# Placing the gates and the head inputs of a mixture of experts by DMAs between SBUF rows

## The diff under test

The 0/1 matrices and their products are gone. The gates stay in full float32 (no high and low part); the last step of the choice writes each of them twice, and a transpose puts them on 128 rows. A DMA then takes 16 of these rows and writes each to 8 neighbouring partitions: 16 such DMAs a block, of 256 KB each, into a ring of 4 gate buffers instead of 2. The head inputs go from `h_hi` and `h_lo` by 8 DMAs a block, each writing 64 partitions of 2 KB, and the rows of the up weights are reordered to match. All these DMAs are issued by SyncE in one order, with the stores of the output among them.

```diff
-    place_t = over("ctx_t", "place_t", [P, 2, HP, P], F32R)
-    place_g = over("ctx_t", "place_g", [P, HG1, EG, P], F32R)
+    gated1 = over("ctx_t", "gated1", [P, 2, BLOCK])
...
-    gate_t = over("values", "gate_t", [P, 2, 2, BLOCK], F32R)
-    place_raw = nc.alloc_sbuf_tensor_at("D_place_raw", [P, 2, 2 * HP * P], F32, offset=before.home["values"])
-    parts = over("values", "parts", [P, BT, 2, 2, HG1 * E1], F32R)
+    gate_t = over("values", "gate_t", [P, 2, 2, BLOCK])
+    twice = over("values", "twice", [P, BT, 2, HG1 * E1 * 2])
...
-    gate = over("keys", "gate", [P, 2, 2, BLOCK], skip=KEYS_HALF)
+    gate = over("keys", "gate", [P, GRING, 2, BLOCK], skip=KEYS_HALF)
...
-    PREPARE = {2: ("turn", 0), 3: ("project", 0), 6: ("logit", 0), 7: ("place_up", 0), 10: ("place_up", 1),
-               14: ("place_up", 2), 18: ("place_up", 3), 26: ("turn_gate", 0), 30: ("turn_gate", 1)}
+    PREPARE = {2: ("turn", 0), 3: ("project", 0), 6: ("logit", 0), 26: ("turn_gate", 0), 28: ("turn_gate", 1)}
     NPREP = len(PREPARE)
-    GATES = {4 * v + s: ("place_gate", (v, s)) for v in range(QUADS) for s in range(2)}
-    NGATE = len(GATES)
-    EXP_AT, SPLIT_AT = 6, 25
+    EXP_AT = 6
+    HEAD_DMAS = 2 * HP
...
+    def place_heads(sp, k):
+
+        sp.wait_ge(s_heads, k + 1)
+        wait(sp, s_up, UNITS * (k - 1))
+        for hp in range(HP):
+            for low, part in enumerate((h_hi, h_lo)):
+                sp.dma_start(up_in[low::2, k % 2, hp, :].bitcast(F32),
+                             part[32 * hp:32 * hp + 32, :].bitcast(F32).unsqueeze(1).to_broadcast(
+                                 [32, 2, BLOCK])).then_inc(s_up_in[k % 2], 16)
+
+    def place_gate(sp, k, v):
+
+        if v % (QUADS // 2) == 0:
+            sp.wait_ge(s_job_done, jobs_before(k) - 1 + v // (QUADS // 2))
+        wait(sp, s_read, QUADS * k + v - GRING + 1)
+        for s in range(2):
+            half, h = divmod(v // EG * 2 + s, HG1)
+            row = h * 2 * E1 + v % EG * E1
+            sp.dma_start(gate[:, v % GRING, s, :],
+                         gate_t[row:row + E1, k % 2, half, :].unsqueeze(1).to_broadcast(
+                             [E1, HD1 // 2, BLOCK])).then_inc(s_gate[v % GRING], 16)
+
+    def store(sp, k):
         out_rows = io["out"].rearrange("(t p) d -> p t d", p=P)
-        with sp.Fori(0, BLOCKS) as k:
-            sp.wait_ge(s_x4, k + 1)
-            sp.dma_start(out_rows[:, bass.ds(k * BT, BT), :],
-                         x_sb[:, bass.ds(k * BT, BT), :]).then_inc(s_out, 16)
+        sp.wait_ge(s_x4, k + 1)
+        sp.dma_start(out_rows[:, k * BT:(k + 1) * BT, :], x_sb[:, k * BT:(k + 1) * BT, :]).then_inc(s_out, 16)
+
+    def move(sp, sums_of_last):
+        place_heads(sp, 0)
+        sp.wait_ge(before.s_score, before.exps)
+        for v in range(2):
+            place_gate(sp, 0, v)
+        sums_of_last()
+        for k in range(BLOCKS):
+            for v in range(2 if k == 0 else 0, GRING):
+                place_gate(sp, k, v)
+            if k + 1 < BLOCKS:
+                place_heads(sp, k + 1)
+            place_gate(sp, k, GRING)
+            if k > 0:
+                store(sp, k - 1)
+            for v in range(GRING + 1, QUADS):
+                place_gate(sp, k, v)
+        store(sp, BLOCKS - 1)
         sp.wait_ge(s_out, 16 * BLOCKS)
...
-            elif kind == "place_up":
-                pe.wait_ge(s_heads, p + 1)
-                T.matmul(ps_p[:], place_t[:, 0, arg, :], h_hi[:], start=True, stop=False)
-                m = T.matmul(ps_p[:], place_t[:, 1, arg, :], h_lo[:], start=False, stop=True)
...
-            elif kind == "turn_gate":
-                pe.wait_ge(s_parts, p + 1)
+            else:
+                pe.wait_ge(s_chosen, p + 1)
                 for i in range(BT):
                     m = T.transpose(ps_p[:, i * P:(i + 1) * P],
-                                    parts[:, i, arg].rearrange("p a e -> p (a e)").bitcast(F32), ident[:])
-            else:
-                v, s = arg
-                half, h = divmod(v // EG * 2 + s, HG1)
-                m = T.matmul(ps_p[:], place_g[:, h, v % EG, :], gate_t[:, parity, half, :],
-                             start=True, stop=True)
+                                    twice[:, i, arg, :], ident[:])
             m.then_inc(s_job, 1)
 
...
+            if u == 0:
+                pe.wait_ge(s_up_in[parity], 16 * HEAD_DMAS * (k // 2 + 1))
...
-            elif kind == "place_up":
-                done = V.tensor_copy(up_in[:, parity, arg, :], ps_p[:])
...
-            elif kind == "turn_gate":
-                done = V.tensor_copy(gate_t[:, parity, arg, :], ps_p[:])
             else:
-                v, s = arg
-                wait(dve, s_read, QUADS * p + v - 1)
-                done = V.tensor_copy(gate[:, v % 2, s, :], ps_p[:])
+                done = V.tensor_copy(gate_t[:, p % 2, arg, :], ps_p[:])
             done.then_inc(s_job_done, 1)
...
-        def split_gates(p, n):
-
-            wait(dve, s_job, n)
-            chain.settle()
-            w = weight[:].rearrange("p (t q h) e -> p t q (h e)", t=BT, q=2)
-            chain.step(V.tensor_copy(parts[:, :, :, 0, :], w))
-            V.tensor_tensor(parts[:, :, :, 1, :], w, parts[:, :, :, 0, :].bitcast(F32),
-                            ALU.subtract).then_inc(s_parts, 1)
...
-                ins = V.tensor_tensor(weight[:], weight[:], chosen[:, 0], ALU.mult)
+                both = [P, CHOICES[1] * E1, 2]
+                V.tensor_tensor(twice[:].rearrange("p t q (c a) -> p (t q c) a", a=2),
+                                weight[:].rearrange("p c e -> p (c e)").unsqueeze(2).to_broadcast(both),
+                                chosen[:, 0].rearrange("p c e -> p (c e)").unsqueeze(2).to_broadcast(both),
+                                ALU.mult).then_inc(s_chosen, 1)
+                return
...
+            dve.wait_ge(s_gate[v % GRING], 16 * 2 * (QUADS // GRING * k + v // GRING + 1))
...
-            V.scalar_tensor_tensor(to, ps_e[:], b_down[:, v % EG:v % EG + 1], gate[:, v % 2],
+            V.scalar_tensor_tensor(to, ps_e[:], b_down[:, v % EG:v % EG + 1], gate[:, v % GRING],
...
-        EXPERTS_AT = {4: 0, 5: 1, 6: 2, 7: 3, 8: 4, 9: 5, 11: 6, 22: 7, 23: 8}
+        EXPERTS_AT = {4: 0, 5: 1, 6: 2, 22: 3, 23: 4}
...
-            w_up[s, product, :, s] = w1.transpose(2, 0, 1, 3)
+            w_up[s, :, product, s] = w1.transpose(2, 0, 1, 3)
```

More of the change, by code:

```diff
@@ L1187 @@
     ps_e: object
+    s_score: object
     s_exp: object
@@ L1198 @@
     load_over_values: object
-    store: object
+    move: object
     on_tensor: object
@@ L1230 @@
     choose: object
-    split_gates: object
     split_weights: object
-    round_places: object
     all_blocks: object
@@ L1254, in head_experts @@
     EG = 2
+    GRING = 4
     QUADS = HP * EG
@@ L1277, in head_experts @@
     assert taken["k_t", 0] <= before.home["k_lo"] + CTX * 4 - before.home["k_t"]
-    gate_t = over("values", "gate_t", [P, 2, 2, BLOCK], F32R)
-    place_raw = nc.alloc_sbuf_tensor_at("D_place_raw", [P, 2, 2 * HP * P], F32, offset=before.home["values"])
-    parts = over("values", "parts", [P, BT, 2, 2, HG1 * E1], F32R)
+    gate_t = over("values", "gate_t", [P, 2, 2, BLOCK])
+    twice = over("values", "twice", [P, BT, 2, HG1 * E1 * 2])
     w_down = over("values", "w_down", [P, PAIRS, 32])
-    assert taken["values", 0] == KT * HEADS * 2 * DK * 4
+    assert taken["values", 0] <= KT * HEADS * 2 * DK * 4
     left = over("queries", "left", CHOICES)
@@ L1285, in head_experts @@
     assert taken["queries", 0] == GROUPS * SEQ * 4
-    gate = over("keys", "gate", [P, 2, 2, BLOCK], skip=KEYS_HALF)
+    gate = over("keys", "gate", [P, GRING, 2, BLOCK], skip=KEYS_HALF)
     gated = over("keys", "gated", [P, 2, 2, BLOCK], skip=KEYS_HALF)
-    gated1 = over("keys", "gated1", [P, 2, BLOCK], skip=KEYS_HALF)
     assert taken["keys", KEYS_HALF] <= KEYS_HALF
@@ L1307, in head_experts @@
     s_w_first = sem("s_w_first")
-    s_w_place = sem("s_w_place")
     s_w = sem("s_w")
@@ L1320, in head_experts @@
     s_gated = sem("s_gated")
-    s_parts = sem("s_parts")
-    s_place = sem("s_place")
     s_heads = sem("s_heads")
+    s_chosen = sem("s_chosen")
+    s_up_in = [sem(f"s_up_in{i}") for i in range(2)]
+    s_gate = [sem(f"s_gate{i}") for i in range(GRING)]
     s_wo = sem("s_wo")
@@ L1352, in jobs @@
     def jobs(last):
-        at = {**GATES, **({} if last else PREPARE)}
-        return {u: (n, at[u]) for n, u in enumerate(sorted(at))}
+        return {} if last else {u: (n, PREPARE[u]) for n, u in enumerate(sorted(PREPARE))}
     def jobs_before(k):
-        return NPREP + (NPREP + NGATE) * k
+        return NPREP * (k + 1)
     def load(sp):
@@ L1368, in load_over_values @@
     def load_over_values(sp):
-        sp.dma_start(place_raw[:, 0, :], io["place_t"].rearrange("p a b c -> p (a b c)")).then_inc(s_w_place, 16)
-        sp.dma_start(place_raw[:, 1, :], io["place_g"].rearrange("p a b c -> p (a b c)")).then_inc(s_w, 16)
```

(59 more changed lines are left out.)

## What the kernel has to compute

```python
BS, L, D = (4, 256, 128)
H, E, K = (8, 16, 2)            # heads, experts, chosen experts
HD = D // H                     # 16;  I = 512 // H = 64
h = x @ Wm + bm
t = h.reshape(bs * L_ * H, HD)
logits = t @ expert_emb
w = jax.nn.softmax(logits, axis=-1)
topw, topi = jax.lax.top_k(w, K)
hmid = jax.nn.gelu(jnp.einsum('td,edi->tei', t, W1) + b1, approximate=False)
eo = jnp.einsum('tei,eio->teo', hmid, W2) + b2
sel = jnp.take_along_axis(eo, topi[:, :, None], axis=1)
comb = (sel * topw[:, :, None]).sum(axis=1)
out = comb.reshape(bs, L_, d)
return out @ Wo + bo
...
x = x + _L1_xattn_ref(...)      # attention, the sublayer before
x = x + _L1_ffn_ref(_layernorm(x, axis=-1), ...)
```

## Baseline

| | |
|---|---|
| time before, median of 3 runs | 1656.99 us (1650.79 to 1658.23) |
| profiled execution: its own time, its span | 1647.92 us, 1645.8 us |
| whole span, busy | TensorE 1468.3 us (89%), VectorE 1098.0 us (67%), ScalarE 1251.6 us (76%), GpSimd 360.8 us (22%) |
| window 1390 to 1440 us (inside the head experts), busy of 50 us | TensorE 48.67, VectorE 37.78, ScalarE 35.11, GpSimd 9.86; granted TensorE clock 1.00; DMA share 0.02 |
| queue q1, whole span | 65600 packets, 95.09 MB, 23.5% of the span of 16 DMA engines |
| the attention's DMAs between SBUF rows (`C_keys<-C_k_hi`) | x128, 200.1 KB each, median 4.2 us from issue to landing |
| GELU of 128x1024 (`D_hidden`) | x256, 275.5 us busy in all |
| ScalarE table loads and the exponent in the head experts | 1.283 us a load, two a block; 0.632 us an exponent |

### Its profile

The page is one execution under the profiler, slowest core; times in us unless marked ns, Lnnn a source line. Parts: engine busy times, 40 slices in busy tenths (PEclk is TensorE's granted clock), DMA queues, the critical chain, the costliest instruction groups (busy, mean ns, idle before and its releaser), DMA issues.

```text
span 1645.8 us, 44836 instructions
## 1 busy us (share of the span) xinstructions
PE 1468.3 (89%) x18328; PEld 898.9 (55%) x18328; DVE 1098.0 (67%) x2798; ACT 1251.6 (76%) x1537; POOL 360.8 (22%) x280
## 2 busy tenths in 40 slices
PE   3455988998899999999999999998988999999996
PEld 2345978988545555555555555554434555555553
DVE  6997576676545657657565765665777787778763
ACT  0444435555899999999999999999965677767764
POOL 7541674030400201102020110000011222122222
PEclk9776999999999999999999999999999999999999
DMA  9502122532432444443244443325000000000000
GB/s 315 167 1 72 41 84 76 134 91 71 99 68 71 112 95 87 98 90 79 72 112 96 90 98 89 72 46 138 13 4 1 7 7 7 1 8 7 8 4 10
DMA packets 71949, 112.73 MB, mean 68 GB/s; under 512 B 14656, under 2 KB 56896, under 8 KB 71360
## 3 DMA queue, kind: packets, MB, share of 16 engines
q1 hardware_dynamic: 65600, 95.09, 23.5%
q0 software_dynamic: 6144, 14.76, 2.9%
HBM read 41.36 MB, written 18.35 MB: 36 GB/s over the span
## 4 chain that ended last, share of the span: by engine, by line
PE 41%; ACT 25%; issue 15%; DVE 8%; DMA 1%; DVEq 0%; POOL 0%; ACTq 0%; SPq 0%; POOLq 0%
ACT C_probs L2221 23%; PE C_ps_s L1422 7%; PE C_ps_s L1431 7%; PE C_ps_o L2112 4%; PE C_ps_s L865 4%; PE C_ps_s L852 3%; PE C_ps_o L1447 2%; PE C_ps_s L2097 2%; PE C_ps_p L1412 2%; PE C_ps_s L832 2%; PE C_ps_p L2054 1%; PE C_ps_s L821 1%; DVE C_den_t L2393 1%; ACT D_hidden L1510 1%; DVE D_gated L1650 1%
## 5 line engine op out<-in xcount | busy, mean ns | idle before, releaser
L2221 ACT ACTIVATE C_probs<-C_ps_s 128x1024 f32<-128x1024 f32 x832 | 767.9, 1100 | 13.1 <-PE C_ps_s L2097 12.8
L2112 PE MATMUL C_ps_o<-C_probs,C_values 128*16 128x256 f32 x6656 | 440.4, 382 | 1.9 <-DVE C_o_t L2389 1.2
L1510 ACT ACTIVATE D_hidden<-C_ps_s,D_b_up 128x1024 f32<-128x1024 f32 x256 | 275.5, 1114 | 133.1 <-PE C_ps_s L1422 132.9
L2097 PE MATMUL C_ps_s<-C_queries,C_keys 32*128 32x256 f32 x3328 | 211.7, 328 | 27.7 <-ACT C_probs L2221 26.0
L2112 PEld LDWEIGHTS C_ps_o<-C_probs,C_values 128*16 128x16 f32 x6656 | 154.2, 96 | 140.6 <-issue 5.2
L2097 PEld LDWEIGHTS C_ps_s<-C_queries,C_keys 32*128 32x128 f32 x3328 | 127.0, 183 | 158.0 <-ACT C_probs L2221 136.2
L2266 POOL TENSOR_TENSOR C_o_t<-C_o_t,C_den_t 128x512 f32<-128x512 f32 x32 | 46.8, 1462 | 675.6 <-DVE C_den_t L2393 675.6
L1422 PE MATMUL C_ps_s<-D_up_in,D_w_up_r 128*128 128x512 f32 x512 | 185.4, 443 | 2.1 <-ACT D_hidden L1510 2.1
L1525 POOL TENSOR_TENSOR D_gated<-D_gated,D_gated 128x1024 f32<-128x1024 f32 x32 | 76.3, 2383 | 322.3 <-DVE D_gated L1650 322.3
L1422 PEld LDWEIGHTS C_ps_s<-D_up_in,D_w_up_r 128*128 128x128 f32 x512 | 77.4, 190 | 110.6 <-ACT D_hidden L1510 88.2
L1431 PE MATMUL C_ps_s<-D_hidden,D_w_down 128*32 128x512 f32 x1024 | 137.0, 608 | 0.8 <-ACT D_hidden L1510 0.8
(11 more groups left out here) (311 smaller groups left out, 2222.1 us busy)
## 6 DMA issues: line engine op xcount, KB each, us to landing
C_keys<-C_k_hi SPq DMA_DIRECT2D x128, 200.1 KB, 4.2
C_ctx_t<-ctx_t_dram SPq DMA_DIRECT2D x16, 800.5 KB, 4.6
C_keys<-C_k_lo SPq DMA_DIRECT2D x64, 200.1 KB, 4.1
B_sorted_rows<-B_zeros SPq DMA_DIRECT2D x2, 2944.0 KB, 14.7
B_unit_in<-B_sorted_rows SPq DMA_DIRECT2D x46, 128.0 KB, 2.4
B_result_rows<-B_unit_out SPq DMA_DIRECT2D x46, 128.0 KB
C_queries<-C_q_hi SPq DMA_DIRECT2D x128, 32.0 KB, 2.2
B_w_up<-L_ffn_w_up_dram SPq DMA_DIRECT2D x1, 2304.0 KB
```

The costliest lines, as they stand in the source:

```text
L1510: nc.scalar.activation(hidden[:, u % RING, :, :], ps_u[u % 2][:], ACT.Gelu, bias=b_up[:, u % PAIRS:u % PAIRS + 1]).then_inc(s_hid, 1)
L2097: m = T.matmul(ps_s[bank(k, 2 * step + j // 2)][:, j % 2, i, :], keys[rows, parity, g, kt * P:(kt + 1) * P], queries[rows, parity, g, :], ...
L2112: m = T.matmul(ps_o[32 * j:32 * j + 2 * DK, g % 2, :], values[:, parity, kt, g * HG + j, :], probs[:, slot(parity, 2 * step + j // 2), j % ...
L2221: nc.scalar.activation(probs[:, slot(parity, n)], ps_s[bank(k, n)][:], ACT.Exp, scale=SCORE_SCALE1).then_inc(s_exp, 1)
```

## A guess before measuring

TensorE was taken to bound the head experts. Saving 8.5 us less 0.7 us in each of six middle blocks (47 us), about 6 us in the first and 5 us in the last gave 58 us: 1599 us, range 1586 to 1624 us.

## Timing with the edit

Run time went down by 3.3%.

The kernel after takes 1600.26 us (median of 4 runs, 1597.44 to 1602.58) beside 1656.87 us of the kernel before (1650.79 to 1658.23). The ratio is 0.9669, with a 95% interval of 0.9645 to 0.9693: 3.3% faster. The profiled executions took 1600.69 us (span 1598.9) and 1647.92 us (span 1645.8), so the two traces hold 47 of the 57 us between the medians.

The account below looks back on a forecast made before the run.

Parts of the forecast that it names:

- That TensorE sets the pace: Head experts before the change: TensorE busy 48.67 of 50 us at full clock, ScalarE 35.11 and VectorE 37.78.
- The transfers stay hidden: Middle blocks: 5.1 MB of new writes need about 21 us of a 45 us block, started well ahead of use.
- The forecast's way to a slower kernel: New transfers run one after another at 48 GB/s: 107 us a block, about 2050 us; called unlikely, chance of slower 0.05.
- The saving of 8.5 us a block: Middle blocks: gate products, head inputs' products and shared PSUM bank waits leave TensorE, together 8.5 us a block.
- 0.7 us for ScalarE: Middle blocks: with two buffers between the engines, TensorE waits perhaps 0.7 us a block where ScalarE loads its tables.
- 7.8 us a steady block: Each of six middle blocks: 8.5 us saved less 0.7 us of new waiting, 47 us in all.
- the gate products' part: 16 products a block leave TensorE, 0.23 or 0.43 us each, 0.33 us on average, so 5.3 us.
- about 1 us for waits: TensorE's waits for the shared PSUM bank, about 1 us a block, go too.
- The head inputs' products: Eight products a block leave TensorE, estimated at 0.28 us each, 2.2 us.
- The sum of 58 us: Whole kernel: 47 us in six middle blocks, about 6 us in the first block and 5 us in the last.
- the last block: The last block of the head experts, which has gates only, saves 5 us.
- the first stretch: The first block, which runs beside the end of the attention, saves about 6 us.

## Looking back

### Why the prediction was right in direction and time, and where its terms missed

**The main cause.** The 16 gate products, the 8 products of the head inputs and the copies that they waited for had held TensorE, the engine that sets the pace of the head experts; the DMAs took them off it. A block fell from 53.5 to 47.1 us. With 16 products a block put back on TensorE alone the kernel took 1625.34 us in place of 1600.26 (a block of 49.9 us); with VectorE's copies and the waits for them as well, 1637.78 us (51.5 us); with the head inputs' products and copies too, 1648.26 us (53.0 us), beside 1653.74 us of the kernel before in the same measurement. So of 6.4 us a block, put back in this order, 2.8 us were the gate products themselves, 1.6 us their hand-over through the shared PSUM bank, 1.5 us the head inputs' work, and 0.5 us stay unassigned.

**That TensorE sets the pace: right.** It was busy 48.7 of 50 us before and is busy 45.1 of 47 us after.

**The transfers stay hidden: right, though their size was wrong.** For the 5.1 MB that the transfers write a block the forecast took 21 us of DMA time, from the 246 GB/s at full share that the queue had over the kernel before. The trace shows a share of 0.79 of 47 us, 37 us for them and a store of the output, and a gate transfer lands after 6.6 us. The ring of four buffers covers that: VectorE waits for no DMA in a steady block. With nearly all the old compute work put back beside the transfers a block took 53.0 us, not more than the 53.5 us without them. The forecast's way to a slower kernel, transfers one after another at 48 GB/s, did not happen; the rate of a steady block is 118 GB/s. The Trainium skill, SBUF — State Buffer, section "Who interferes with whom", says that DMAs reach SBUF by ports of their own and never contend with a compute engine; the traces agree, with a GELU of 1113 ns beside the transfers and 1114 ns without them.

**The saving of 8.5 us a block, less 0.7 us for ScalarE: too large, in both terms.** The forecast had 7.8 us a steady block, and the traces show 6.4 us. With the gates' exponent replaced by a GELU, so that ScalarE loads no table in the middle blocks, a block took 53.1 us in the kernel before (1652.69 us in all, no measurable difference in time) and 45.6 us in the kernel after (1590.16 us in all). So the removed work was worth 7.5 us and not 8.5 us. The loads cost 0.4 us a block before and 1.5 us after: the change uncovered 1.1 us of them and not 0.7 us, as TensorE, which had waited 0.24 us there, waits 1.67 us. The two together are the 1.4 us.

In the 8.5 us it was the gate products' part that was too large: each was counted at its full hold of TensorE. Four units with two gate products took 5.85 us and take 5.26 us without, 0.59 us for the 0.66 us that were counted. The unit with the first of them went from 1.14 to 1.00 us, 0.14 us for 0.23 us, though a like unit just ahead takes 0.94 us; three GELUs follow there on ScalarE without a gap, 1.04 us each. Eight such groups make 4.7 us a block, near the 2.8 + 1.6 = 4.4 us that putting the products and their copies back cost, where the forecast had 5.3 us and about 1 us for waits. The head inputs' products, forecast at 2.2 us, cost 1.5 us when they were put back with their copies, and filled 1.2 us of TensorE's wait at the table loads besides.

**The sum of 58 us was near the measured 57 us partly by luck.** From the first GELU to the last, the traces have 431.7 us before (1194.8 to 1626.5) and 383.5 us after (1196.2 to 1579.7): 48.2 us less. Of that, 30.5 us are five steady blocks (267.5 to 237.0 us between their copies of `D_xt`), 8.0 us the first block and the start of the second (69.4 to 61.4 us), and 9.7 us the end, which holds the sixth middle block and the last. With 6.4 us for each middle block the six save 38 us, less 1.6 us for one at a lowered clock, where the forecast had 47 us; the last block saves 3.3 us where it had 5 us, and the first stretch 8.0 us where it had 6 us.

The rest of the difference between the medians isn't in the stage as these two executions show it. The profiled execution of the kernel before is a quick one: 1647.92 us, 9 us under its median, where the timed runs of that kernel lie between 1650.54 and 1659.87 us; that of the kernel after, 1600.69 us, is at its median. In two later measurements the kernel before had medians of 1653.01 and 1653.74 us, from which the fall is 53 us. The trace of after also has stretches at a lowered clock: one steady block took 48.7 us with a granted clock of 0.66 in one stretch of 5 us, 1.6 us lost. A kernel that issues the attention's last small transfers ahead of the first gate transfers had 376.3 us from first GELU to last, without such a block and with a first stretch 5.7 us shorter, yet took 1598.15 us. Where an execution of the kernel before loses the 9 us that its profiled one did not is open.

### What to carry to other kernels

When an engine paces a stage, work that only reorders rows is worth moving from it to idle DMA engines, if the result is needed a fixed time later and a ring of buffers covers the landing time (here 6.6 us). Price what is removed by the length of the unit that held it, with and without, rather than by the instruction's own hold: where two buffers tie two engines, removed work partly turns into waiting. Look for stalls of the next engine, here the 2.6 us of table loads a block, that the removed jobs had been hiding.

### What the runs showed of the hardware

**VectorE held by GpSimd.** Two kinds of VectorE instructions became longer though nothing in them changed: the comparisons of `D_weight` or `D_left` with `D_best` that write `D_hit`, from 0.68 to 2.38 or 2.39 us, and the cast to `D_h_hi`, from 0.59 to 1.76 us, each in all six middle blocks. The timeline of the kernel after (GpSimd and VectorE) shows what runs beside them:

```profile
1331.52 2.39 POOL L1539 TENSOR_TENSOR D_gated<-D_gated,D_gated 128x1024 f32<-128x1024 f32 x1 [5.51 <-DVE D_gated L1648]
1332.07 2.39 DVE L1624 TENSOR_TENSOR D_hit<-D_left,D_best 128x512 f32<-128x512 f32 x1
...
1354.12 2.38 POOL L1539 TENSOR_TENSOR D_gated<-D_gated,D_gated 128x1024 f32<-128x1024 f32 x1 [8.87 <-DVE D_gated L1648]
...
1354.25 0.75 DVE L1570 TENSOR_SCALAR D_h_t<-C_ps_p,D_bm 128x512 f32<-128x512 f32 x1 [0.20 <-PE C_ps_p L1425]
1355.04 1.76 DVE L1591 CAST D_h_hi<-D_h_t 128x512 fp32r<-128x512 f32 x1
```

In the kernel before, without a GpSimd instruction beside it and then with one up to 1268.98 us:

```profile
1203.18 0.42 DVE L1590 CAST D_h_hi<-D_h_t 128x512 fp32r<-128x512 f32 x1
...
1268.67 0.60 DVE L1590 CAST D_h_hi<-D_h_t 128x512 fp32r<-128x512 f32 x1
```

The comparison and the cast of the kernel after begin inside a GpSimd addition and end 0.55 and 0.30 us after it (1334.46 against 1333.91, 1356.80 against 1356.50); the cast of the kernel before also ended 0.29 us after its addition (1269.27 against 1268.98). The writing of `D_h_t`, which reads PSUM, began inside the same addition as the cast and kept the 0.75 us that it has in the kernel before. In the kernel before, VectorE copied gates out of PSUM in that time, and those copies kept their 0.69 us. Without the copies VectorE runs ahead into the addition. It can have cost little here, as VectorE has 14 us of slack a block. The Trainium skill, SBUF — State Buffer, section "Who interferes with whom", says that VectorE and GpSimd share one pair of ports, locked for a whole instruction, which an instruction of VectorE with two SBUF inputs, or a copy or cast in its two-port mode, needs too. These rows agree with it; in which mode the cast ran they don't show.

**The clock after a short wait.** In the kernel after, TensorE's wait of 1.67 us for ScalarE, up to 1410.36 us, was once followed by slow products. Its timeline:

```profile
1410.36 0.73 PE L1445 MATMUL C_ps_s<-D_up_in,D_w_up_r 128*128 128x512 f32 x2 [1.67 <-ACT D_hidden L1524]
1411.02 1.93 PE L1454 MATMUL C_ps_s<-D_hidden,D_w_down 128*32 128x512 f32 x8
1412.88 1.22 PE L1445 MATMUL C_ps_s<-D_up_in,D_w_up_r 128*128 128x512 f32 x2
1414.03 1.27 PE L1454 MATMUL C_ps_s<-D_hidden,D_w_down 128*32 128x512 f32 x8
1415.23 0.74 PE L1445 MATMUL C_ps_s<-D_up_in,D_w_up_r 128*128 128x512 f32 x2
```

The down products at 1411.02 us take 1.93 us where they take 1.07 us elsewhere; the granted clock of 1410 to 1415 us is 0.66, a mean between full speed (2.4 GHz) and half of it (1.2 GHz). That block took 48.7 us in place of 47.1 us. After a wait of 7.1 us in the first block the clock was 0.51 from 1214 to 1220 us. The Trainium skill, TensorE: Matmul & The Clock Gate, section "What's actually happening", has it that "the default state is throttled, and activity releases the throttle"; the falls after waits agree. Why the same wait of 1.67 us had no such consequence in four of the five blocks measured, these runs don't show.

**The rate of replicating transfers.** The transfers of a steady block, most of them gate transfers with 16 source rows written 8 times each, ran at 118 GB/s with a share of 0.79, about 150 GB/s at full share, against 246 GB/s for the queue of the kernel before. Whether the few source rows or something else slows them wasn't tried.
